# Routing weights spread by DMA, and the weight matrices' low parts made by VectorE, in the second mixture of an eight-stage kernel

### What does this kernel compute?

```python
def _L1_ffn_ref(hidden_states, gate_w, gate_bias, w_gate, w_up, w_down, sh_gate, sh_up, sh_down):
    ...
    tkw = jnp.take_along_axis(scores, tki, axis=1)
    tkw = tkw / (tkw.sum(-1, keepdims=True) + 1e-20)
    tkw = tkw * SCALE
    combine = (jax.nn.one_hot(tki, E, dtype=tkw.dtype) * tkw[..., None]).sum(1)
    g = jax.nn.silu(jnp.einsum('th,eih->tei', h, w_gate))
    u = jnp.einsum('th,eih->tei', h, w_up)
    routed = jnp.einsum('tei,ehi->th', g * u * combine[:, :, None], w_down)
    sg = jax.nn.silu(h @ sh_gate.T)
    shared = sg * (h @ sh_up.T) @ sh_down.T
    return (routed + shared).reshape(B, S, Hd)
```

### What does the change do?

The routing phase no longer splits the weights into three bf16 parts. TensorE turns them as f32, ScalarE copies them to an SBUF tile `combT`, and SyncE stores that in a DRAM tensor `k.comb` (32 x 2048 f32), in four transfers. In the experts' phase SyncE loads, for each of the 32 routed experts of a chunk, one row of 512 weights from there to all 128 partitions, into one of four buffers; the pick matrices, their load and the product CB are gone, and VectorE multiplies by the loaded tile. GpSimd's program is gone: VectorE makes the matrices' low parts, those of the first two experts at the head of a chunk, and those of expert e + 2 in its step e, between `hidden` and `hidden_low`. The semaphore counts shift accordingly.

```diff
--- before.py
+++ after.py
@@ -1922,24 +1922,27 @@
         one = ph.sb("one", [P, NT, E32])
         comb = ph.sb("comb", [P, NT, E32])
         sums = ph.sb("sums", [P, NT])
-        parts = ph.sb("parts", [P, NT, 3, E32], BF16)
+        combT = ph.sb("combT", [E32, N])
         L = ph.ps("L", [P, NT, E32])
-        T = ph.ps("T", [3 * E32, 2, 2 * S], BF16)
-        l_ready, sig_done, dve_step, parts_ready, turned, taken = (
-            ph.sem(n) for n in ("l_ready", "sig_done", "dve_step", "parts_ready", "turned", "taken"))
+        T = ph.ps("T", [E32, 4, S])
+        l_ready, sig_done, dve_step, comb_ready, turned, taken, stored = (
+            ph.sem(n) for n in ("l_ready", "sig_done", "dve_step", "comb_ready", "turned", "taken", "stored"))
         with nc.Block() as block:
+
+            @block.sync
+            def _(sp):
+                for q in range(NT // TPB):
+                    sp.wait_ge(taken, q + 1)
+                    sp.dma_start(k.comb[:, q * S:(q + 1) * S], combT[:, q * S:(q + 1) * S]).then_inc(stored, 16)
+                sp.wait_ge(stored, 16 * (NT // TPB))
 
             @block.tensor
             def _(pe):
                 turn_logits(nc, k, w.logitsT, L, E32).then_inc(l_ready, 1)
-                pe.wait_ge(parts_ready, 1)
+                pe.wait_ge(comb_ready, 1)
                 for q in range(NT // TPB):
-                    if q >= 2:
-                        pe.wait_ge(taken, q - 1)
                     for i in range(TPB):
-                        t = q * TPB + i
-                        mm = nc.tensor.transpose(T[:, q % 2, i * P:(i + 1) * P], parts[:, t].rearrange("p a e -> p (a e)"),
-                                                 k.identb[:])
+                        mm = nc.tensor.transpose(T[:, q, i * P:(i + 1) * P], comb[:, q * TPB + i, :], k.identf[:])
                     mm.then_inc(turned, 1)
 
             @block.scalar
@@ -1948,7 +1951,7 @@
                 nc.scalar.activation(sc[:], L[:], ACT.Sigmoid).then_inc(sig_done, 1)
                 for q in range(NT // TPB):
                     act.wait_ge(turned, q + 1)
-                    nc.scalar.copy(r.combT[:, q * S:(q + 1) * S], T[:, q % 2, 0:S]).then_inc(taken, 1)
+                    nc.scalar.copy(combT[:, q * S:(q + 1) * S], T[:, q, :]).then_inc(taken, 1)
 
             @block.vector
             def _(dve):
@@ -2002,11 +2005,7 @@
                 step.after(v.tensor_scalar(sums[:], sums[:], 1e-20, None, ALU.add))
                 step.after(v.reciprocal(sums[:], sums[:]))
                 step.after(v.tensor_tensor(comb[:], comb[:], sums[:].unsqueeze(2).to_broadcast(wide), ALU.mult))
-                step.after(v.tensor_scalar(comb[:], comb[:], SCALE1, None, ALU.mult))
-                step.after(v.tensor_copy(parts[:, :, 0, :], comb[:]))
-                step.after(v.tensor_tensor(comb[:], comb[:], parts[:, :, 0, :], ALU.subtract))
-                step.after(v.tensor_copy(parts[:, :, 1, :], comb[:]))
-                v.tensor_tensor(parts[:, :, 2, :], comb[:], parts[:, :, 1, :], ALU.subtract).then_inc(parts_ready, 1)
+                v.tensor_scalar(comb[:], comb[:], SCALE1, None, ALU.mult).then_inc(comb_ready, 1)
 
 
 def gated_experts_phase(nc, k, io, r):
@@ -2033,12 +2032,11 @@
         prod = ph.sb("prod", [P, 2, S])
         full = ph.sb("full", [P, 2, S])
         hid = Pair.of(ph, "hid", [P, NHID, S])
-        picks = ph.sb("picks", [3 * E32, E32, P])
-        pick = ph.sb("pick", [3 * E32, E32, P], BF16)
+        NCB = 4
+        comb = ph.sb("comb", [P, NCB, S])
         G, U = ph.ps("G", [P, 2, S]), ph.ps("U", [P, 2, S])
-        CB = ph.ps("CB", [P, 2, S])
         Y = ph.ps("Y", [P, 2, 2, D])
-        p_loaded, p_ready = ph.sem("p_loaded"), ph.sem("p_ready")
+        comb_loaded = [ph.sem(f"comb_loaded{i}") for i in range(NCB)]
         w_loaded = [ph.sem(f"w_loaded{i}") for i in range(NW)]
 
         w_high, w_split, gu_ready, sil_done, prod_done, full_done, hid_high, hid_done, down_done = (
@@ -2057,24 +2055,24 @@
 
             @block.sync
             def _(sp):
-                sp.dma_start(picks[:], io["c_pick"]).then_inc(p_loaded, 16)
                 with sp.Fori(0, NC) as c:
                     for e in range(NE):
                         sp.wait_ge(w_split, c * NE + slot_before(e) + NW + 1)
                         sp.dma_start(raw[:, e % NW], io["w_gated"][e]).then_inc(w_loaded[e % NW], 16)
-                sp.wait_ge(p_loaded, 16)
+                        if e < E32:
+                            sp.wait_ge(full_done, c * NE + e + (1 + SHARED if e >= NCB else 1))
+                            sp.dma_start(comb[:, e % NCB, :], k.comb[e:e + 1, bass.ds(c * S, S)].to_broadcast([P, S])
+                                         ).then_inc(comb_loaded[e % NCB], 16)
 
             @block.tensor
             def _(pe):
                 def up(c, e):
                     wg, wu, _ = matrices(e % NW)
                     pe.wait_ge(w_split, c * NE + e + NW + 1)
-                    pe.wait_ge(full_done, c * NE + e + 1)
+                    pe.wait_ge(full_done, c * NE + e + NCB + SHARED - 1)
                     for w, ps in ((wg, G), (wu, U)):
                         for kd in range(KD):
-                            product(nc, ps[:, e % 2, :], w[:, kd, :], k.xnT[:, kd, bass.ds(c * S, S)], kd == 0, kd == KD - 1)
-                    mm = nc.tensor.matmul(CB[:, e % 2, :], pick[:, e % E32, :], r.combT[:, bass.ds(c * S, S)],
-                                          start=True, stop=True)
+                            mm = product(nc, ps[:, e % 2, :], w[:, kd, :], k.xnT[:, kd, bass.ds(c * S, S)], kd == 0, kd == KD - 1)
                     mm.then_inc(gu_ready, 1)
 
                 def down(c, e):
@@ -2088,7 +2086,6 @@
                                      e == 0 and i % 2 == 0, e == NE - 1)
                     mm.then_inc(down_done, 1)
 
-                pe.wait_ge(p_ready, 1)
                 with pe.Fori(0, NC) as c:
                     for e in range(NE):
                         up(c, e)
@@ -2106,7 +2103,7 @@
                     nc.scalar.copy(W.high[:, e % NW], raw[:, e % NW]).then_inc(w_high, 1)
 
                 def hidden_high(c, e):
-                    act.wait_ge(full_done, c * NE + e + 3)
+                    act.wait_ge(full_done, c * NE + e + NCB + SHARED + 1)
                     act.wait_ge(down_done, c * NE + slot_before(e, NHID) + NW + 1)
                     nc.scalar.copy(hid.high[:, e % NHID, :], full[:, e % 2, :]).then_inc(hid_high, 1)
 
@@ -2122,13 +2119,6 @@
                             matrices_high(c, e + 2)
                         hidden_high(c, e)
 
-            @block.gpsimd
-            def _(pool):
-                with pool.Fori(0, NC) as c:
-                    for e in range(NE):
-                        pool.wait_ge(w_high, c * NE + e + 1)
-                        low_part(nc.gpsimd, W[:, e % NW], raw[:, e % NW]).then_inc(w_split, 1)
-
             @block.vector
             def _(dve):
                 def hidden(c, e):
@@ -2140,21 +2130,28 @@
                     if e >= E32:
                         dve.sem_inc(full_done, 1)
                     else:
-                        nc.vector.tensor_tensor(full[:, i, :], prod[:, i, :], CB[:, i, :], ALU.mult).then_inc(full_done, 1)
+                        dve.wait_ge(comb_loaded[e % NCB], c * (16 * (E32 // NCB)) + (e // NCB) * 16 + 16)
+                        nc.vector.tensor_tensor(full[:, i, :], prod[:, i, :], comb[:, e % NCB, :], ALU.mult).then_inc(full_done, 1)
+
+                def matrices_low(c, e):
+                    dve.wait_ge(w_high, c * NE + e + 1)
+                    low_part(nc.vector, W[:, e % NW], raw[:, e % NW]).then_inc(w_split, 1)
 
                 def hidden_low(c, e):
                     dve.wait_ge(hid_high, c * NE + e + 1)
                     low_part(nc.vector, hid[:, e % NHID, :], full[:, e % 2, :]).then_inc(hid_done, 1)
 
-                dve.sem_inc(full_done, 2)
+                dve.sem_inc(full_done, NCB + SHARED)
                 dve.sem_inc(prod_done, 2)
                 dve.sem_inc(w_split, NW)
                 dve.sem_inc(y_added, TPB)
-                dve.wait_ge(p_loaded, 16)
-                nc.vector.tensor_copy(pick[:], picks[:]).then_inc(p_ready, 1)
                 with dve.Fori(0, NC) as c:
+                    matrices_low(c, 0)
+                    matrices_low(c, 1)
                     for e in range(NE):
                         hidden(c, e)
+                        if e + 2 < NE:
+                            matrices_low(c, e + 2)
                         hidden_low(c, e)
                     dve.wait_ge(down_done, c * NE + NE + NW)
                     for i in range(TPB):
@@ -2166,7 +2163,6 @@
     with ExitStack() as ctx:
         ph = Phase(nc, ctx, "moe1")
         r = Routes()
-        r.combT = ph.sb("combT", [3 * E32, N], BF16)
         w = Weights(ph)
```

(3 more changed lines are left out.)

### What did one profiled run look like?

How to read it: one execution, slowest core, us unless ns; L and a number is a source line. 1 busy time by engine, 2 the same in 40 slices (tenths; PEclk the granted TensorE clock), 3 DMA queues, 4 the chain that set the end, 5 groups by cost and what they waited for, 6 DMA issues and landing times. The chain is left out here.

```text
span 2837.3 us, 40279 instructions
## 1 busy us (share of the span) xinstructions
PE 2235.4 (79%) x13814; PEld 1657.7 (58%) x13818; DVE 1777.8 (63%) x3598; ACT 1191.4 (42%) x1685; POOL 844.0 (30%) x689
## 2 busy tenths in 40 slices
PE   6898729976998729999999978999826928709992
PEld 4433429975433428888888865333425927609992
DVE  4697439876797466767676773676344746716663
ACT  3476316642376324444444434565413503314440
POOL 4111233334111214434344434000243244151114
PEclk7799759987899759999999988999767969859996
DMA  4432027734421012222222225221015321043213
GB/s 141 141 100 68 17 98 245 229 101 124 115 70 47 10 50 90 79 94 89 84 90 86 89 87 168 63 58 37 6 48 176 129 70 50 23 153 132 96 53 98
DMA packets 168979, 262.76 MB, mean 93 GB/s; under 512 B 22752, under 2 KB 103033, under 8 KB 168752
## 3 DMA queue, kind: packets, MB, share of 16 engines
q1 hardware_dynamic: 161168, 242.59, 27.2%
q0 software_dynamic: 7680, 18.52, 2.2%
HBM read 206.49 MB, written 55.05 MB: 92 GB/s over the span
## 5 line engine op out<-in xcount | busy, mean ns | idle before, releaser
L814 ACT ACTIVATE att_probs<-att_ST 128x1024 f32<-128x1024 f32 x384 | 378.3, 1023 | 210.4 <-PE att_ST L675 104.9
L76 POOL TENSOR_TENSOR experts_W_low<-experts_raw,experts_W_high 128x768 fp32r<-128x768 f32 x136 | 251.3, 1849 | 417.6 <-ACT experts_W_high L2106 417.6
L775 DVE TENSOR_REDUCE att_M<-att_SA 128x1 f32<-128x512 f32 x512 | 318.7, 683 | 81.2 <-PE att_SA L660 79.3
L76 DVE TENSOR_TENSOR experts_hid_low<-experts_full,experts_hid_high 128x512 fp32r<-128x512 f32 x136 | 244.8, 1800 | 105.5 <-ACT experts_hid_high L2111 105.5
L660 PE MATMUL att_SA<-att_Ks,att_Qs 48*128 48x512 f32 x768 | 280.2, 517 | 20.1 <-DMA att_Qs<-qparts 8.1
L76 POOL TENSOR_TENSOR matrices_W_low<-matrices_raw,matrices_W_high 128x2048 fp32r<-128x2048 f32 x29 | 133.8, 4615 | 368.3 <-ACT matrices_W_high L1764 368.3
L81 PE MATMUL experts_Y<-matrices_W_high,experts_hT_high 128*128 128x256 f32 x768 | 227.1, 296 | 1.5 <-DVE experts_hT_low L76 1.5
L675 PE MATMUL att_ST<-att_Qs,att_Ks 50*128 50x512 f32 x768 | 189.9, 470 | 46.3 <-DMA att_Qs<-att_mT 22.3
L660 PEld LDWEIGHTS att_SA<-att_Ks,att_Qs 48*128 48x128 f32 x768 | 113.9, 195 | 185.8 <-DVE att_M L775 111.6
L712 PE MATMUL att_O<-att_probs,att_Vg 128*32 128x512 f32 x1536 | 215.7, 635 | 1.6 <-ACT att_probs L814 1.6
L83 PE MATMUL experts_Y<-matrices_W_high,experts_hT_low 128*128 128x256 f32 x768 | 214.6, 279 | 0.0
(11 more groups left out here) (374 smaller groups left out, 6040.5 us busy)
## 6 DMA issues: line engine op xcount, KB each, us to landing
experts_raw<-in_w_gated SPq DMA_DIRECT2D x136, 384.0 KB, 3.0
matrices_raw<-in_L_ffn_w SPq DMA_DIRECT2D x32, 1024.0 KB, 7.0
matrices_raw<-in_L_ffn_W SPq DMA_DIRECT2D x16, 1024.0 KB, 7.0
kparts<-att_probs SPq DMA_DIRECT2D x48, 256.0 KB
qparts<-att_probs SPq DMA_DIRECT2D x48, 256.0 KB
att_Ks<-kparts SPq DMA_DIRECT2D x96, 128.0 KB, 2.9
att_Qs<-qparts SPq DMA_DIRECT2D x96, 128.0 KB, 3.2
matrices_raw<-in_L_ffn_c_fc SPq DMA_DIRECT2D x8, 1024.0 KB, 6.2
```

Source lines behind the costliest of these rows:

```text
L76: return vector.tensor_tensor(pair.low, full, pair.high.bitcast(F32), ALU.subtract)
L775: ins = nc.vector.tensor_reduce(M[:, G % 2, c:c + 1], SA[:, at % RING, :], AX.X, ALU.max)
L814: nc.scalar.activation(probs[:, kt % 2, j2], ST[:, j2], ACT.Exp).then_inc(exp_done, 1)
```

### What were the times without the change?

| what | value |
|---|---|
| time, median of 3 | 2828.33 us (2825.16 to 2829.62) |
| profiled execution, own time | 2839.09 us |
| its span | 2837.3 us |
| PE, DVE, ACT, POOL busy over the span | 79%, 63%, 42%, 30% |
| second mixture's experts, first to last product | 1061.9 to about 1677 us |
| window 1300 to 1336 us: PE, DVE, ACT, POOL busy | 36.00, 26.80, 15.99, 14.81 us |
| the same window: granted clock, DMA share | 1.00, 0.28 |
| GpSimd's matrices' low part, 128 x 768 | 136 times, 1849 ns each |
| an expert's matrices, 384 KB | 136 transfers, 3.0 us from issue to landing |

### What was expected?

The prediction took TensorE to set the pace where the change acts. From 2828 us it took 31 for the loop's slots and 6 at the start, and added 3 at the turns: 2794 us, range 2785 to 2807.

### Did it help?

The edit saved 1.1% of the run time.

The changed kernel takes 2798.66 us (median of 4, 2785.26 to 2808.24) against 2828.97 us before (median of 4, 2825.16 to 2833.04): ratio 0.989, 95% interval 0.9852 to 0.9928. On another chip, beside other runs of the kernel before, it took 2794.41 us (2790.88 to 2804.36) against 2833.88 us: ratio 0.9867, 0.9834 to 0.99.

A forecast was written before the change was run, and what follows sets the result against it.

The forecast's parts named there:

- The size of the slot: Second mixture's loop: without the spreading product (CB) an expert takes 4.18 us, not 4.41; 136 experts save 31 us.
- The room on VectorE: Experts' loop: VectorE's differences and two multiplications sum to about 3.0 us per expert, under 4.18, a quarter of it free.
- The strongest way it named to a slower kernel: 512-element difference stays 1.93 us without GpSimd, the 768-element one takes 2.9; VectorE needs 6.2 us, kernel near 3065; slower 0.03.
- The start: Ahead of the experts' phase: without 1.5 MB of pick constants the first matrices land sooner; net about 6 us earlier.
- The prediction's other terms: At the start: store and its wait, about 2 us, and f32 turns, against 2.3 us from the bf16 parts' removal.
- The turns: Three outer-loop turns: the low part follows VectorE's four additions (1.4 us); about 1 us lost at each, 3 in all.
- The prediction's sum: Whole kernel: 2828 - 31 - 6 + 3 = 2794 us.

### Why was the prediction right on the total, and which of its steps were off?

**The main cause.** The kernel got 1.1% faster because TensorE sets the pace of the second mixture's experts' loop, and the change takes one product of 512 columns per expert out of it, the one that spread an expert's weights to all partitions. The distance between two experts' first products fell from 4.41 to 4.18 us, and the loop (from its first product to the end of the last addition of Y) from 616.2 to 589.4 us. With one product that nobody reads put back in that place, and the rest of the change kept, the distance was 4.41 us and the loop 615.2 us again, and the kernel took 2822.8 us (2829.4 before, beside it).

**The size of the slot.** The prediction put 0.23 us on this product, 31 us for 136 experts. This holds: 4.41 - 4.18 = 0.23 us. Where nothing else came in, in the kernel with the weights by DMA, the low parts on GpSimd and the product of SiLU and U in PSUM, a chunk of 34 experts took 145.2 us from one addition of Y to the next, before 153.05 us: 7.9 us less, and 34 x 0.23 = 7.8.

**The room on VectorE.** The prediction said 0.9 us for the matrices' low part (768 elements), 0.69 us for that of the hidden values (512 elements) once GpSimd is silent, 3.0 us per expert in all. Measured: 0.96, 0.69 and 3.03 us of 4.18. The strongest way it named to a slower kernel, that VectorE stays slow without GpSimd (3065 us), did not come.

**What it did not see: the weights by DMA need something done about GpSimd.** The prediction looked only at whether VectorE has time for the low parts, and not at what the other half of the change does to the multiplication by the weights. With the low parts moved alone the loop took 615.1 us, a gain of 1.1; with the weights by DMA alone, GpSimd still at work, 604.3 us, a gain of 11.9; both together 26.9. By DMA the weights come to SBUF and not to PSUM, so their multiplication has two operands in SBUF. Beside GpSimd's difference, which also reads SBUF, it took 2.33 us instead of 0.69. Unlike the hidden values' difference, which was slow before, it lies in the chain of ScalarE and VectorE, and that chain then paced the loop at 4.34 us. With the one operand put in PSUM the same kernel was back at 4.18 us. That is what the move of the low parts to VectorE is worth here: it keeps the multiplication short. It is not the only cure: with the low parts left on GpSimd and that operand in PSUM the loop took 582.7 us, 6.8 less than with the change, as its turns cost less. The Trainium skill, "SBUF — State Buffer", section "Who interferes with whom", says that a VectorE instruction with two SBUF inputs contends with a GpSimd instruction that reads SBUF, that the ports the two share are locked and not split, and that the order of issue decides which of them blocks. The traces agree: in three kernels the slow VectorE instruction, whichever it was, started behind GpSimd's (by 0.06 us or 0.47 us at the median) and ended 0.55 us behind its end, while GpSimd's own took 1.84 to 1.85 us beside it and 1.80 to 1.83 us without it; GpSimd's started first each time, and no run shows the other order.

**The start, forecast 6 us.** Measured 6.1: from the weights' scaling to the first product 14.45 us instead of 20.55. With the 1.5 MB transfer of the pick constants put back ahead of the first matrices it was 20.15. So the transfer is 5.7 us of it by this pair; over all profiles the stretch is 13.3 to 15.4 us without that transfer (five) and 19.8 to 20.6 us with it (three), so a microsecond either way is chance. The prediction's other terms nearly cancel, as it said: from the weights' scaling to the issue of the first matrices it is 6.98 us (before: 6.77). The bf16 parts' removal gave 2.4 us (forecast 2.3), the f32 transposes and copies took 1.1 us more, and from the last copy to the issue of the matrices, where the store now lies, it took 2.3 us instead of 0.8 (forecast about 2 for the store and its wait).

**The turns, forecast 3 us lost.** At the three turns of the outer loop, from one chunk of tokens to the next, the prediction expected TensorE to wait about 1 us longer each. This term was sized too small. The loop gained 26.9 us where the slots are worth 31.3: 4.4 us were lost. TensorE's idle time at a turn grew by 0.78 us (1.81 to 2.59), 2.3 us for three, near the forecast. The rest goes with TensorE's clock, which the prediction left out: behind every turn of the changed kernel the mean granted clock was 0.57 to 0.64 over the next 4 us, so most of that stretch ran at the 1.2 GHz level, and 10 to 12 products went through instead of 17. Before, that happened behind the first turn only, and the chunk behind it took 154.67 us against 153.05 for each of the next two. By this price of 1.6 us the changed kernel's two further falls would cost 3.2 us, where 2.1 are left, so the split between idle time and clock is rough.

Why the clock falls there is open. The idle time alone, grown from 1.8 to 2.6 us, does not bring it about: with the product put back the idle time was 2.59 us and with the low parts moved alone 2.69 us, and the clock behind all six turns was at 1.00; and before, it fell once behind 1.81 us. It fell behind all turns only where the distance was 4.18 us and the idle time 2.6 us both. The Trainium skill, "TensorE: Matmul & The Clock Gate", section "Part 1: The HAM clock gate (the "warmup" mystery)", says that the clock follows how busy TensorE has been of late; no run here tells what in that tips it.

**The total.** The prediction's sum, 34 us less, against 33.0 us measured from the start of the weights' scaling to the end of the last addition of Y, and 2794 us against a median of 2798.7 us, on another chip 2794.4 us. Four executions of the changed kernel spread over 23 us, with mean clocks from 0.868 to 0.882, so the medians can't tell 33 from 30 us; a stretch of one trace between two fixed instructions can. That the median lies within 5 us of the forecast is in part luck: stages that the change does not touch differed by 10.6 us between the two profiles. And the slots' gain came in nearly full only because the multiplication by the weights stayed short, which the prediction had not looked at.

### What carries over to other kernels?

A product that only copies a row to all partitions costs a full slot where TensorE sets the pace; a transfer issued some steps ahead did the same here at no cost that the loop shows, with room on the DMA engines (their share rose from 0.27 to 0.48). When an operand moves from PSUM to SBUF, look at which VectorE instructions now have two SBUF operands and what GpSimd reads at that moment: one instruction in the chain blocked behind a GpSimd instruction ate 21.7 us of a gain of 33.5 in the loop. And judge halves of a change together: here they gave 1 and 12 us alone and 27 together.

### What did the runs show of the hardware that was not expected?

- A 512-element VectorE difference or product of two SBUF tiles takes 0.69 us alone; beside a GpSimd difference of SBUF tiles (1.84 us) that started first it ended 0.54 to 0.56 us behind GpSimd's end, whenever it started, in all 383 cases of three kernels: 1.93 us when it started 0.47 us late, 2.33 us when it started 0.06 us late. GpSimd's own time changed by 0.05 us at most. With one operand in PSUM a multiplication takes 0.69 us beside GpSimd too: 4 cases in the kernel before and 8 in the one with that operand put in PSUM began and ended within GpSimd's instruction.
- TensorE's clock fell to the 1.2 GHz level for most of the next 4 us (0.57 to 0.64 at the mean) behind idle times of 2.6 us in 9 of 9 turns at 4.18 us per expert, and in none of 6 at 4.41 us per expert with idle times as long. Behind 1.7 us it fell in none of 3 at 4.18 us per expert and in none of 3 at 4.34, behind 1.8 us at 4.41 us per expert in 1 of 3.
